# Attention with eight score buffers, two iterations per loop turn and later stages one or two steps further back

### What does this kernel compute?

```python
x = L0_attn_x                                   # [2, 2048, 512] f32, 16 heads of 32
xn = _layernorm(x, axis=-1)
attn1 = softmax(einsum('bhqd,bhkd->bhqk', q1, k1) / sqrt(32))
attn2 = softmax(einsum('bhqd,bhkd->bhqk', q2, k2) / sqrt(32))
out = einsum('bhqk,bhkd->bhqd', attn1 - lam * attn2, v)     # lam: one per head
x = x + out @ o_w.T + ffn(xn)
```

### What was edited?

The score buffers are eight pairs instead of four, so the iteration's number modulo two also picks a buffer, and the loops are written with two iterations (eight steps) to a turn. ScalarE's first exponential of a tile moves from the tile's own step to the next one, in which both are done. Transposes are four steps behind the newest tile instead of three, the products with v six and seven instead of five and six, the fold and the output eight instead of seven. VectorE's reciprocal for the second softmax moves from one step behind to two and stands earlier in the step; `keep` has a second copy. The number of steps after the last tile is one more, and the amount of computation is the same.

```diff
@@ -490,19 +490,20 @@
 PAIRS = TILES // 2
 HUGE = 3.0e38
 
-TURN, MEET, MET, LEAVE = 3, 5, 6, 7
+SLOTS_P = 2 * TPB
+TURN, MEET, MET, LEAVE = 4, 6, 7, 8
 
 DVE_READS = [(t, 0) for t in range(TPB)]
 DOUBLE = (1, 3)
 ACT_READS = [(t, n) for t in range(TPB) for n in range(4) if (t, n) not in DVE_READS]
 
 
-def tile_of(i, t, back):
-
-    d, place = divmod(t - back, TPB)
+def tile_of(i, s, back):
+
+    d, place = divmod(s % TPB - back, TPB)
     if isinstance(i, int) and not 0 <= i + d < ITERS:
         return None
-    return i + d, place
+    return i + d, place, (s - back) % SLOTS_P
 
 
 def attend(nc, qd, kd, vd, lam, od):
@@ -516,7 +517,7 @@
         q = [sb(f"q{t}", [P, 2, P], F32R) for t in range(TPB)]
         k = sb("k", [P, 2, 2, S], F32R)
         v = sb("v", [P, S // P, DH])
-        p = [[sb(f"p{m + 1}_{t}", [P, S]) for m in range(2)] for t in range(TPB)]
+        p = [[sb(f"p{m + 1}_{s}", [P, S]) for m in range(2)] for s in range(SLOTS_P)]
         aT = [sb(f"aT{t}", [P, S // P, 2 * P]) for t in range(2)]
         ident = sb("ident", [P, P])
         fold = sb("fold", [P, DH])
@@ -527,7 +528,7 @@
         recip = sb("recip", [P, TPB])
         coef1 = sb("coef1", [P, 1])
         coef = sb("coef", [P, TPB])
-        keep = sb("keep", [P, 2, 2])
+        keep = sb("keep", [P, 2, 2, 2])
         o_sb = sb("o_sb", [P, 2 * P])
         o_out = [sb(f"o_out{j}", [P, 2, DH]) for j in range(2)]
         p_s = [ps(f"p_s{j}", [P, HALF]) for j in range(2)]
@@ -553,14 +554,13 @@
 
         def run(eng, step):
 
-            for i in range(2):
-                for t in range(TPB):
-                    step(i, t)
-            with eng.Fori(2, ITERS) as i:
-                for t in range(TPB):
-                    step(i, t)
+            for s in range(SLOTS_P):
+                step(s // TPB, s)
+            with eng.Fori(1, ITERS // 2) as r:
+                for s in range(SLOTS_P):
+                    step(r * 2 + s // TPB, s)
             for n in range(LEAVE - 1):
-                step(ITERS + n // TPB, n % TPB)
+                step(ITERS + n // TPB, n)
 
         @block.sync
         def _(sp):
@@ -589,7 +589,7 @@
                             sp.wait_ge(av_done, v_head * (S // P // 2))
                         sp.dma_start(v[:, :, :].rearrange("p t d -> p (t d)"),
                                      vd[bass.ds(v_head, 1), :, :, :].rearrange("o p t d -> (o p) (t d)")).then_inc(v_in, 16)
-                    if t % 2:
+                    if t % 2 == 0:
                         done = tile_of(i, t, TPB + LEAVE)
                         if done:
                             results(done[0], done[1] // 2)
@@ -617,7 +617,7 @@
             loads(HEADS - 1, 1, v_head=HEADS - 1)
             loads(HEADS - 1, 2)
             loads(HEADS - 1, 3)
-            for n in range(PAIRS - 5, PAIRS):
+            for n in range(PAIRS - 6, PAIRS):
                 results(n // 2, n % 2)
             for j in range(2):
                 sp.wait_ge(o_slot[j], ITERS * 16 + 16)
@@ -639,7 +639,7 @@
                                      start=True, stop=True)
                 last.then_inc(scores, 1)
 
-            def turn(i, t, n):
+            def turn(i, t, s, n):
 
 
 
@@ -654,9 +654,9 @@
                 for c in range(4):
                     at = (4 * n + c) * P
                     twice = n == 1 and t in DOUBLE
-                    last = pe.matmul(p_t[n % 2][:, c, :], p[t][0][:, at:at + P], ident[:, :], start=True, stop=not twice, is_transpose=True)
+                    last = pe.matmul(p_t[n % 2][:, c, :], p[s][0][:, at:at + P], ident[:, :], start=True, stop=not twice, is_transpose=True)
                     if twice:
-                        last = pe.matmul(p_t[n % 2][:, c, :], p[t][1][:, at:at + P], ident[:, :], start=False, stop=True,
+                        last = pe.matmul(p_t[n % 2][:, c, :], p[s][1][:, at:at + P], ident[:, :], start=False, stop=True,
                                          is_transpose=True)
                 last.then_inc(turned, 1)
 
@@ -682,8 +682,9 @@
                     last = pe.matmul(p_f[:, c, :], o_sb[:, c * P:(c + 1) * P], fold[:, :], start=True, stop=True)
                 last.then_inc(folded, 1)
 
-            def step(i, t):
-                here, old, meets, met, left = (tile_of(i, t, b) for b in (0, TURN, MEET, MET, LEAVE))
+            def step(i, s):
+                t = s % TPB
+                here, old, meets, met, left = (tile_of(i, s, b) for b in (0, TURN, MEET, MET, LEAVE))
                 if here:
                     half(i, t, 0)
                 if old:
@@ -694,15 +695,15 @@
                     turn(*old, 1)
                 if here:
                     half(i, t, 2)
-                if t % 2 and meets:
+                if t % 2 == 0 and meets:
                     meet(meets[0], meets[1] // 2, 0)
                     meet(meets[0], meets[1] // 2, 1)
-                if t % 2 == 0 and met:
+                if t % 2 and met:
                     meet(met[0], met[1] // 2, 2)
                     meet(met[0], met[1] // 2, 3)
                 if old:
                     turn(*old, 2)
-                if t % 2 and left:
+                if t % 2 == 0 and left:
                     fold_o(left[0], left[1] // 2)
                 if here:
                     half(i, t, 3)
@@ -719,29 +720,27 @@
                 act.activation(aT[t // 2][:, 4 * n:4 * n + 4, (t % 2) * P:(t % 2 + 1) * P], p_t[n % 2][:, :, :], ACT.Copy)\
                    .then_inc(read_act, 1)
 
-            def exp(i, t, m):
+            def exp(i, t, s, m):
 
                 act.wait_ge(lifted, (i * 4 + t) * 4 + 2 * m + 2)
                 if m == 0 and t % 2 == 0 and (not isinstance(i, int) or i):
                     act.wait_ge(kept, i * 2 - 2 + t // 2 + 1)
                     act.wait_ge(coefs, i * 8 - 8 + 2 * t + 4)
-                act.activation(p[t][m][:, :], p[t][m][:, :], ACT.Exp, bias=nmax[:, t, m:m + 1], scale=-1.0,
+                act.activation(p[s][m][:, :], p[s][m][:, :], ACT.Exp, bias=nmax[:, t, m:m + 1], scale=-1.0,
                                accum_out=sums[:, t, m:m + 1]).then_inc(expd, 1)
 
-            def step(i, t):
-                here, last, old, met = (tile_of(i, t, b) for b in (0, 1, TURN, MET))
+            def step(i, s):
+                last, old, met = (tile_of(i, s, b) for b in (1, TURN, MET))
+                if last:
+                    exp(*last, 0)
+                if old:
+                    read(old[0], old[1], 1)
                 if last:
                     exp(*last, 1)
                 if old:
-                    if (old[1], 0) in ACT_READS:
-                        read(*old, 0)
-                    read(*old, 1)
-                if here:
-                    exp(i, t, 0)
-                if old:
-                    read(*old, 2)
-                    read(*old, 3)
-                if t % 2 == 0 and met:
+                    read(old[0], old[1], 2)
+                    read(old[0], old[1], 3)
+                if s % 2 and met:
                     act.wait_ge(av_done, met[0] * 2 + met[1] // 2 + 1)
                     act.activation(o_sb[:, :], p_o[:, :], ACT.Copy).then_inc(o_read, 1)
 
@@ -750,50 +749,48 @@
 
         @block.vector
         def _(dve):
-            def lift(i, t, n):
+            def lift(i, t, s, n):
 
                 m = n // 2
                 dve.wait_ge(scores, i * 16 + 4 * t + n + 1)
-                if n == 0 and (not isinstance(i, int) or i):
-                    dve.wait_ge(turned, (i * 4 + t) * 4 - 12)
+                if n == 0 and (not isinstance(i, int) or i >= 2):
+                    dve.wait_ge(turned, (i * 4 + t) * 4 - 28)
                 if n % 2:
                     dve.wait_ge(lifted, i * 16 + 4 * t + n)
                 at = (n % 2) * HALF
-                dve.tensor_scalar(p[t][m][:, at:at + HALF], p_s[n % 2][:, :], -1.0, low[:, t, m:m + 1] if n % 2 else HUGE,
+                dve.tensor_scalar(p[s][m][:, at:at + HALF], p_s[n % 2][:, :], -1.0, low[:, t, m:m + 1] if n % 2 else HUGE,
                                   ALU.mult, ALU.min, accum_out=(nmax if n % 2 else low)[:, t, m:m + 1]).then_inc(lifted, 1)
 
-            def step(i, t):
-                here, last, old, left = (tile_of(i, t, b) for b in (0, 1, TURN, LEAVE))
+            def step(i, s):
+                here, exped, whole, old, left = (tile_of(i, s, b) for b in (0, 2, 3, TURN, LEAVE))
                 if here:
-                    lift(i, t, 0)
-                if old and (old[1], 0) in DVE_READS:
+                    lift(*here, 0)
+                if exped:
+                    dve.wait_ge(expd, (exped[0] * 4 + exped[1]) * 2 + 2)
+                    dve.reciprocal(recip[:, exped[1]:exped[1] + 1], sums[:, exped[1], 1:2]).then_inc(recipd, 1)
+                if old:
                     dve.wait_ge(turned, (old[0] * 4 + old[1]) * 4 + 1)
                     ot = old[1]
```

(43 more changed lines are left out.)

### Where does the old version spend its time?

One profiled execution on the slowest core, in us unless ns is written; L12 is line 12 of the kernel. 1 busy time (PEld: TensorE's weight loads), 2 busy tenths in 40 slices (PEclk: granted clock), 3 DMA queues, 4 the chain that ended last, 5 costly groups with the idle time before them and its releaser, 6 DMA issues. The chain is left out here.

```text
span 4756.9 us, 112097 instructions
## 1 busy us (share of the span) xinstructions
PE 4446.8 (93%) x32592; PEld 3351.9 (70%) x32592; DVE 3443.7 (72%) x7046; ACT 3290.7 (69%) x4730; POOL 2620.1 (55%) x3291
## 2 busy tenths in 40 slices
PE   8999799999999999999999999999988999999998
PEld 6888566666666666666666666666668999997767
DVE  4434499999999999999999999999984322221115
ACT  3333499999999999999999999999983211111111
POOL 2222478888888888888888888888870000000110
PEclk9999899999999999999999999999999999998999
DMA  8655677787778778877887787788763000015968
GB/s 285 204 194 201 163 159 157 158 171 162 158 160 172 158 158 164 168 158 155 171 164 157 159 172 159 157 165 170 156 126 108 34 32 36 30 37 176 283 203 291
DMA packets 523056, 748.39 MB, mean 157 GB/s; under 512 B 133363, under 2 KB 341235, under 8 KB 520960
## 3 DMA queue, kind: packets, MB, share of 16 engines
q0 software_dynamic: 89984, 356.88, 38.3%
q1 hardware_dynamic: 411904, 365.73, 27.6%
q10 hardware_dynamic: 21120, 25.17, 1.6%
HBM read 281.50 MB, written 160.71 MB: 93 GB/s over the span
## 5 line engine op out<-in xcount | busy, mean ns | idle before, releaser
L728 ACT ACTIVATE attend_p<-attend_p,attend_nmax 128x2048 f32<-128x2048 f32 x1024 | 2065.1, 2017 | 130.6 <-DVE attend_p L762 129.3
L657 PE MATMUL attend_p_t<-attend_ident,attend_p 128*128 128x128 f32 x8192 | 1369.6, 279 | 206.5 <-ACT attend_aT L719 178.8
L657 PEld LDWEIGHTS attend_p_t<-attend_ident,attend_p 128*128 128x128 f32 x8192 | 954.2, 140 | 752.9 <-ACT attend_aT L719 373.8
L637 PE MATMUL attend_p_s<-attend_k,attend_q 128*128 (+1 forms) x4096 | 1458.7, 437 | 27.3 <-DMA attend_q<-qd 20.3
L762 DVE TENSOR_SCALAR_CACHE_REDUCE attend_p<-attend_p_s,attend_low 128x1024 f32<-128x1024 f32 x1024 | 1310.5, 1280 | 60.3 <-PE attend_p_s L637 47.1
L762 DVE TENSOR_SCALAR_CACHE_REDUCE attend_p<-attend_p_s 128x1024 f32<-128x1024 f32 x1024 | 1244.0, 1215 | 33.2 <-PE attend_p_s L637 33.1
L719 ACT ACTIVATE attend_aT<-attend_p_t 128x512 f32<-128x512 f32 x1536 | 866.4, 599 | 13.0 <-PE attend_p_t L657 9.6
L837 POOL TENSOR_TENSOR attend_p<-attend_p 128x512 f32<-128x512 f32 x512 | 808.2, 1579 | 0.0
L831 POOL TENSOR_SCALAR attend_p<-attend_p,attend_coef 128x1536 f32<-128x1536 f32 (+1 forms) x512 | 685.6, 1339 | 107.7 <-POOL attend_coef L826 107.7
L637 PEld LDWEIGHTS attend_p_s<-attend_k,attend_q 128*128 128x128 f32 x4096 | 623.0, 192 | 48.7 <-issue 34.6
L671 PE MATMUL attend_p_o<-attend_aT,attend_v 128*32 128x256 f32 x8192 | 548.9, 385 | 1.0 <-ACT attend_o_sb L746 1.0
(11 more groups left out here) (169 smaller groups left out, 6677.4 us busy)
## 6 DMA issues: line engine op xcount, KB each, us to landing
attend_p<-attend_p POOLq DMA_DIRECT2D x256, 768.0 KB, 6.0
attend_p<-attend_p POOLq DMA_DIRECT2D x256, 512.0 KB, 4.8
attend_k<-kd SPq DMA_DIRECT2D x256, 256.0 KB, 5.7
attend_q<-qd SPq DMA_DIRECT2D x2048, 32.0 KB, 4.0
qd<-project_both SPq DMA_DIRECT2D x64, 512.0 KB, 2.9
kd<-project_both SPq DMA_DIRECT2D x64, 512.0 KB, 2.8
experts_ewg<-in_wge SPq DMA_DIRECT2D x32, 704.0 KB, 6.7
experts_ewu<-in_wue SPq DMA_DIRECT2D x32, 704.0 KB, 8.1
```

Of the source, the lines that this page charges most:

```text
L637: last = pe.matmul(p_s[n % 2][:, c * 512:(c + 1) * 512], q[t][:, n // 2, :], k[:, bass.ds((i // BPB) % 2, 1), n // 2, at:at + 512].rearran ...
L657: last = pe.matmul(p_t[n % 2][:, c, :], p[t][0][:, at:at + P], ident[:, :], start=True, stop=not twice, is_transpose=True)
L728: act.activation(p[t][m][:, :], p[t][m][:, :], ACT.Exp, bias=nmax[:, t, m:m + 1], scale=-1.0, accum_out=sums[:, t, m:m + 1]).then_inc(expd, 1)
```

### What were the times without the change?

| | us |
|---|---|
| median of 3 runs (lowest to highest) | 4758.66 (4758.4 to 4759.14) |
| the profiled execution's own time | 4758.52 |
| its span | 4756.9 |

### What happened to the run time?

The edit saved 1.6% of the run time.

| | before | after |
|---|---|---|
| median, us | 4758.9 | 4684.41 |
| lowest to highest of 4 runs | 4758.4 to 4760.96 | 4677.68 to 4688.2 |
| span of the profiled execution | 4756.9 | 4681.5 |
| its own time | 4758.52 | 4683.1 |

The ratio is 0.9842, with a 95% interval from 0.983 to 0.9854: 74.5 us faster. The prediction was 4693 us, in a range from 4655 to 4752.

A forecast was written before the change was run, and what follows sets the result against it. The prediction took a loop of lift, exponential, read-out, transposes and score half inside one step to bound the kernel, idling VectorE and ScalarE about 0.20 us per tile. 4758.7 - 70 + 4 = 4693 us, range 4655 to 4752.

The forecast's parts named there:

- ScalarE's wait of 102.5 us before the exponentials: ScalarE's idle time before its exponentials, 101 of 102.5 us waiting for VectorE's lift; the change was to remove it.
- a loop inside one step: Lift releases exponential, ScalarE's read-out releases TensorE's transposes, next score half feeds VectorE; about 0.20 us idle per tile.
- 23 us of waits for the accumulating DMA: TensorE's waits for the accumulating DMA, which the extra step for turning was to take off by giving slack.
- 70 us of gain in the steady state: Gain taken over the tiles, about two thirds of the 102 us that ScalarE alone could give back.
- 4 us for the longer fill and drain: Estimated loss for one step more at fill and drain, less than one tile of 5.85 us.
- two thirds of ScalarE's 102 us: Share of ScalarE's possible gain taken as won, 70 us, because VectorE carries the same load.
- VectorE's waits hang on TensorE's order and stay: VectorE's waits, 45 us for scores and 34 us for the fold, hang on TensorE's fixed order and two score tensors.
- The strongest way to the other side: ScalarE's read-outs reach TensorE later, its 173 us of waits grow, VectorE starves: 4790 us; chance of slower 0.09.

### Why the forecast came out, and which parts of it did not

The main cause of the 74.5 us is that the first exponential of a tile no longer stands in the same step as the lift that feeds it, so that ScalarE is out of the loop that set the pace. The forecast said so, and that ScalarE's wait of 102.5 us before the exponentials would go. It went to zero, and with it TensorE's wait for ScalarE's read-outs, from 173.1 to 2.5 us. With ScalarE's old order of the exponentials alone put back the changed kernel took 4734.2 us, against 4684.4 us with the new one and 4758.0 us for the kernel before: 50 of the 74 us hang on it. From the other side, exponentials that were 0.20 us shorter (over 1920 of 2048 columns) sped the kernel before up by 43 us and the changed kernel by 6 us, about the scatter of its runs: before, ScalarE's exponential was in the chain that paced the loop, after, it was not. The traces agree. One can walk back from 3000 to 1000 us, at each instruction to what released it last or, if that was done earlier, to the instruction before it on its engine. In the kernel before, the walk goes from ScalarE back to a lift of VectorE 149 times in 342 tiles, with the old order put back 167 times in 344, and in the changed kernel it never meets ScalarE.

The forecast took this for a loop inside one step. That was too short: the score half behind the released transposes was not waited for (in the piece of trace around 2008 us it was done at 2008.61, and its lift began at 2008.97, behind VectorE's copy). TensorE's delay reached VectorE only at the end of the step, and the next exponential of the same kind came 11.86 us after the first (2004.86 and 2016.72 us in the trace of the kernel before), two steps. So one such exponential counts once in two tiles, and 0.20 us less in each exponential brought 0.088 us a tile, not 0.20.

The price of that place is depth, and the forecast undersold it. It named the extra step only as relief for 23 us of waits for the accumulating DMA, and put no term for it into its sum (the waits fell to 8.7 us). But the second exponential moved from the start of a step to its end as well, which eats most of the added step, and with the exponentials and the reciprocal moved and no step or buffer added the kernel took 6128 us, 29% more. So the new buffers and distances are what makes the move possible, though which of the two it needs was not tried apart; by themselves they are worth little: eight buffers and the longer loop body alone took 4744.9 us, 13 us less than before, and the added depth with the reciprocal's new place another 11 us. TensorE's waits for the DMA fell alongside, from 23.1 us to 12.7 us with the buffers and the longer body alone and to 3.5 us with the depth and the reciprocal's place as well. That is 20 us beside a gain of 24 us, so the relief that the forecast named is the likely reason; no run tested it by itself.

The sum was 70 us of gain in the steady state less 4 us for the longer fill and drain. The measured terms: a tile takes 5.700 us instead of 5.853 in the middle of the stage, which is 78 us over 512 tiles, and from the first lift of the stage to the last the trace has 2915.7 us instead of 2997.2, which is 81.5 us. From the start of the last lift to the end of ScalarE's last instruction of the stage it is 22.0 us instead of 18.0, so 4 us, as estimated. The stage before ended 2.6 us later in the trace of the changed kernel, which the change does not touch. 81.5 - 4 - 2.6 is 74.9 us, where the spans of the two profiled executions differ by 75.4 us (4756.9 - 4681.5). So the gain was put 8 to 11 us too low and the drain was right.

The step that took only two thirds of ScalarE's 102 us was judged, not derived, so that it came so close has some luck in it. Its reason, that VectorE's waits hang on TensorE's order and stay, was half right. VectorE's wait for scores was 45.1 us before and 52.4 after, but its wait for the fold fell from 34.0 to 14.4 us, and in 500 us VectorE stood still for 11 us instead of 17.3. The changed kernel alternates between steps of 5.57 us, in which VectorE has practically no idle time, and steps of 5.76 to 5.90 us, every second one, in which TensorE also folds a pair's output between the third and the fourth score half. The last lift of such a step is late:

```profile
2007.61 0.72 PE L637 MATMUL attend_p_s<-attend_k,attend_q 128*128 x2 [0.20 <-DVE attend_p L761]
...
2009.40 1.07 PE L671 MATMUL attend_p_o<-attend_aT,attend_v 128*32 128x256 f32 x16
...
2010.41 0.66 PE L657 MATMUL attend_p_t<-attend_ident,attend_p 128*128 128x128 f32 x4
2010.90 0.53 PE L682 MATMUL attend_p_f<-attend_fold,attend_o_sb 128*128 128x32 f32 x4
2011.26 0.71 PE L637 MATMUL attend_p_s<-attend_k,attend_q 128*128 x2
...
2012.01 1.28 DVE L761 TENSOR_SCALAR_CACHE_REDUCE attend_p<-attend_p_s,attend_low 128x1024 f32<-128x1024 f32 x1 [0.21 <-PE attend_p_s L637]
```

These are lines of the changed kernel's timeline. TensorE waits 0.20 us for a lift to free a score tensor, then works without a pause through the second score half, the product with v, transposes and the fold to the last score half, and VectorE waits 0.21 us for that. Taking out half of the fold, on top of the shorter exponentials, shortened just those steps and took the kernel from 4678.1 to 4632.5 us, 46 us.

The strongest way to the other side, that ScalarE would settle in a later phase and keep TensorE waiting for read-outs, did not happen: that wait all but vanished.

What the busy shares suggest is wrong here. In the changed kernel ScalarE is busy 497.88 of 500 us, VectorE 489.05. The Trainium skill, Perfetto Trace Analysis, section Identifying the Most-Contended Engine, says to take the engine with the highest occupancy as the most contended and to optimize it first (TensorE it judges by other measures). In this case the measurement decides otherwise: with 0.40 us a tile taken off ScalarE the step went from 5.700 to 5.696 us. ScalarE idles only 5.700 us x (1 - 497.88 / 500) = 0.02 us a tile below the pace that TensorE and VectorE set together, so it would be the next limit, but it does not set the pace of this kernel. How much half the fold would give with the full exponentials was not tried; by that idle time it could be no more than 0.02 us a tile, an estimate of some 12 us.

### What carries over to other kernels?

Where engines run in fixed orders and each has a few per cent of idle time in every step, look for a round of waits that closes over one or two steps, and move the longest instruction in it to work on the step before; then count the whole path behind the moved instruction again, for it needs depth and buffers to match, and without them it costs far more than it brings. Don't take the busiest engine for the limit without shortening its work once: the step times, sorted by what a step contains, pointed at the remaining limit, which a run with less of that work then confirmed.

### What did the runs show of the hardware?

With the exponentials moved and no depth added (the kernel of 6128 us), the granted TensorE clock was 0.84 of full speed between 1000 and 3000 us, against 1.00 in the kernel before and in the changed one. After a wait of 2.70 us for the DMA, a group of four transposes took 1.11 us instead of 0.60 to 0.66, and the score half behind it 1.20 instead of 0.71. Another group, two steps earlier, still took 0.65 us after a wait of 2.75 us, and only the group 2.7 us later took 1.12. The clock moves between 2.4 and 1.2 GHz there, so the wait costs a second time. In line with that, the Trainium skill, TensorE: Matmul & The Clock Gate, Part 1, describes a clock that is halved when the array has stood idle and is given back with activity. The expectation for this run left the clock out; what share of the 17 us for two steps is due to it was not measured.

An exponential over 1920 instead of 2048 columns took 1.806 instead of 2.008 us. By the Trainium skill, ScalarE: Activation LUTs, section Step-by-step: what each stage is for, an element costs 0.833 ns whatever the function, which would make it an estimated 0.107 us for 128 columns. The measured 0.202 us is more, but the edit also replaced the bias from a tensor by a constant, and the two were not separated.
